# Routing of an eight-expert block computed inside the retention stage, group by group

### What is the reference?

```python
# x: (128, 64, 128), 8192 tokens of 128 channels
x = x + _L0_xattn_ref(_layernorm(x, axis=-1), ctx_1024, ctx_1024, Wq, Wk, Wv)   # retention
x = x + _L0_ffn_ref(_layernorm(x, axis=-1), Wg, W1, W2)                          # eight experts
...
# retention
qh = _xpos(q @ Wq); kh = _xpos(k @ Wk, inverse_scale=True); vh = v @ Wv
scores = jnp.einsum('bld,bmd->blm', qh, kh) * mask[None, :, :]
return scores @ vh
# eight experts
scores = xf @ Wg
topk_scores, topk_idx = jax.lax.top_k(scores, 2)
topk_probs = jax.nn.softmax(topk_scores, axis=-1)
...
y = jnp.einsum('ne,enc->nc', combine, eo)
```

### What does the change do?

`route` and the second set of statistics are gone. Their work becomes part of stage A's pipeline: a group whose retention output has been added is normalised, turned, scored, ranked and sent within the next steps of the same loop, which is now six steps deep and unrolled by four. The class `Router`, which stage D already used for its four-expert block, is generalised to two experts per token and called from stage A. The rows are normalised on ScalarE and not on VectorE. The two subtractions of the rounded parts per group move from GpSimd to VectorE. The four projections share three PSUM banks where they had four, so that the fourth projection takes the bank of the first once that is rotated; the bank gained holds the scores and the ranks of the router.

```diff
-def phase_a(m, k, dram):
+def phase_a(m, k, dram, moe):
...
-    bank_qk = k.bank[1:5]
+    bank_qk = k.bank[1], k.bank[2], k.bank[3], k.bank[1]
+    E, W, top = moe.E, moe.W, moe.top
+    router = Router(m, k, moe, k.bank[4][:, 0:GR * E], k.bank[4][:, 256:256 + (GR + 1) * E], 4)
+    row = m.sb("a_row", [P, 4, top, GR, W])
...
+            sp.wait_ge(router.made, router.TABLES + 1)
+            router.fill_spare(sp)
...
+            router.fill_ends(sp)
...
-            def step(s, odd):
-                rotate(s - 2, odd)
+            def take(t):
+                if not live(t):
+                    return
+                for r in range(GR):
+                    last = nc.vector.bn_stats(router.stats[:, r, :], k.x[:, bass.ds(t * GR + r, 1), :])
+                last.then_inc(router.norm_done.sem, 1)
+            def take_rest(t, b, j):
+                if not live(t):
+                    return
+                dve.wait_ge(projected.sem, projected.at(t - 2))
+                dve.wait_ge(rounded.sem, rounded.at(t, j + 1))
+                nc.vector.tensor_tensor(rest[:, b, j, :], (xT, zT)[j][:, b, :], high[:, b, j, :], ALU.subtract
+                                        ).then_inc(split.sem, 1)
+            def step(s, q):
+                odd = q % 2
+                rotate(s - 2, odd, 0)
+                rotate(s - 2, odd, 1)
+                router.place(dve, s - 6, (q - 6) % 4)
+                rotate(s - 2, odd, 2)
+                rotate(s - 2, odd, 3)
+                router.weigh(dve, s - 6, row[:, (q - 6) % 4, :, :, :])
                 mask(s - 3, 1 - odd)
+                take_rest(s - 1, 1 - odd, 0)
                 add(s - 3, 1 - odd)
-            pipelined(dve, 3, step)
+                dve.wait_ge(added.sem, added.at(s - 3))
+                take_rest(s - 1, 1 - odd, 1)
+                take(s - 3)
+                router.collect(dve, s - 3)
+                router.take_scores(dve, s - 5)
+                router.choose(dve, s - 5)
+                router.settle(dve, s - 3, r_normed)
+            pipelined(dve, 6, step, NG, 4)
+            router.plan_tiles(dve)
...
+                pe.wait_ge(r_copied.sem, r_copied.at(t - 4))
...
-                    pe.wait_ge(rotated.sem, rotated.at(t - 1, j + 1))
+                    if j == 0:
+                        pe.wait_ge(rotated.sem, rotated.at(t - 1))
+                    if j == 3:
+                        pe.wait_ge(rotated.sem, rotated.at(t, 1))
...
+            def turn_rows(t, q):
+                if not live(t):
+                    return
+                pe.wait_ge(r_normed.sem, r_normed.at(t))
+                pe.wait_ge(copied.sem, copied.at(t + 3))
+                for r in range(GR):
+                    last = nc.tensor.transpose(tiles(bank_t, r), row[:, q, 0, r, 0:C], k.ident[:, :])
+                last.then_inc(r_turned.sem, 1)
+            def step(s, q):
+                odd = q % 2
+                router.rank(pe, s - 6)
+                turn_rows(s - 5, (q - 5) % 4)
                 project(s - 2, odd, 0)
                 turn(s - 1, 1 - odd)
                 score(s - 3, 1 - odd)
+                if live(s - 5):
+                    pe.wait_ge(r_copied.sem, r_copied.at(s - 5))
+                    pe.wait_ge(router.placed.sem, router.placed.at(s - 6, 2))
+                router.score(pe, s - 5, rT)
                 project(s - 2, odd, 1)
                 turn_z(s - 1, 1 - odd)
                 project_v(s - 2, odd)
                 mix(s - 3, 1 - odd)
-            pipelined(pe, 3, step)
+            pipelined(pe, 6, step, NG, 4)
...
+            def norm_rows(t, q):
+                if not live(t):
+                    return
+                act.wait_ge(router.norm_done.sem, router.norm_done.at(t))
+                if not isinstance(t, int) or t >= 4:
+                    act.wait_ge(sent[q], (t - q) * (per // 4))
+                for r in range(GR):
+                    last = nc.scalar.activation(row[:, q, 0, r, 0:C], k.x[:, bass.ds(t * GR + r, 1), :], ACT.Identity,
+                                                bias=router.away[:, r:r + 1], scale=router.rstd[:, r:r + 1])
+                last.then_inc(r_normed.sem, 1)
+            def label_rows(t, q):
+                if not live(t):
+                    return
+                act.wait_ge(r_normed.sem, r_normed.at(t))
+                nc.scalar.copy(row[:, q, 1, :, 0:C], row[:, q, 0, :, 0:C])
+                for i in range(top):
+                    last = nc.scalar.activation(row[:, q, i, :, W - 1], router.result_row[:, group(t)], ACT.Copy,
+                                                bias=float(i))
+                last.then_inc(labelled.sem, 1)
+            def copy_rows(t):
+                if not live(t):
+                    return
+                act.wait_ge(r_turned.sem, r_turned.at(t))
+                act.wait_ge(router.scored.sem, router.scored.at(t - 1))
+                nc.scalar.copy(rT[:, :], bank_t[:, :]).then_inc(r_copied.sem, 1)
...
-            def step(s, odd):
+            def step(s, q):
+                odd = q % 2
+                copy_rows(s - 5)
+                norm_rows(s - 4, (q - 4) % 4)
                 norm(s, odd)
                 copy_turned(s - 1, 1 - odd)
+                router.guess(act, s - 3)
                 copy_v(s - 2, odd)
-            pipelined(act, 2, step)
+                label_rows(s - 4, (q - 4) % 4)
+                router.power(act, s - 5)
+            pipelined(act, 5, step, NG, 4)
...
-            split.start(pool)
-            def take_rest(t, b, j):
-                if not live(t):
-                    return
-                pool.wait_ge(projected.sem, projected.at(t - 2))
-                pool.wait_ge(rounded.sem, rounded.at(t, j + 1))
-                nc.gpsimd.tensor_tensor(rest[:, b, j, :], (xT, zT)[j][:, b, :], high[:, b, j, :], ALU.subtract
-                                        ).then_inc(split.sem, 1)
+            router.make_tables(pool)
+            def scatter(t, q, half):
+                if not live(t):
+                    return
+                if half == 0:
+                    pool.wait_ge(labelled.sem, labelled.at(t))
+                    pool.wait_ge(router.weighed.sem, router.weighed.at(t))
+                    pool.wait_ge(router.placed.sem, router.placed.at(t))
+                    pool.sem_inc(begun, 1)
+                for r in range(GR):
+                    pool.indirect_dma_start(moe.dram_rows[:, :],
+                                            bass.IndirectOffsetOnAxis(ap=router.index[q][:, half, r:r + 1], axis=0),
+                                            row[:, q, half, r, :], None).then_inc(sent[q], 16)
             def add_parts(t, b, j):
                 if not live(t):
...
                 nc.gpsimd.tensor_tensor(qk[:, b, j, :], part[:, 2 * j, :], part[:, 2 * j + 1, :], ALU.add
                                         ).then_inc(summed.sem, 1)
-            def step(s, odd):
+            def step(s, q):
+                odd = q % 2
                 for j in range(2):
-                    add_parts(s - 1, 1 - odd, j)
-                    take_rest(s, odd, j)
-            pipelined(pool, 1, step)
+                    add_parts(s - 2, odd, j)
+                    scatter(s - 6, (q - 6) % 4, j)
+            pipelined(pool, 6, step, NG, 4)
+            for q in range(4):
+                pool.wait_ge(sent[q], NG // 4 * per)
...
-def experts(m, k, moe, rows, up_dram, down_dram):
-    with ExitStack() as own:
-        mine = Machine(m.nc, own)
-        moe.base, moe.end = (mine.sb(f"part_{n}{moe.E}", [P, moe.E]) for n in ("base", "end"))
-        moe.fill_rows = mine.sb(f"fill_rows{moe.E}", [P, moe.E + moe.spare, GR, moe.W])
-        route(mine, k, moe, rows)
-        mine.clear()
-    run_tiles(m, k, moe, up_dram, down_dram)
-def phase_b(m, k, dram):
+def phase_ab(m, k, dram):
     moe = fresh("B")
     moe.dram_rows, moe.dst = dram["rows_b"], dram["results_b"]
     moe.tile_expert, moe.tile_row = (m.sb("tile_b_" + n, [1, moe.NT], mybir.dt.int32) for n in ("expert", "row"))
-    experts(m, k, moe, k.x, dram["L0_ffn_W1"], dram["L0_ffn_W2"])
+    constants(m, k, dram, "B")
+    router_loads = k.loads
+    with ExitStack() as own:
+        mine = Machine(m.nc, own)
+        constants(mine, k, dram, "A")
+        k.loads = k.loads + router_loads
+        statistics(mine, k, "A")
+        moe.base, moe.end = (mine.sb(f"part_{n}{moe.E}", [P, moe.E]) for n in ("base", "end"))
+        moe.fill_rows = mine.sb(f"fill_rows{moe.E}", [P, moe.E + moe.spare, GR, moe.W])
+        phase_a(mine, k, dram, moe)
+        mine.clear()
+    run_tiles(m, k, moe, dram["L0_ffn_W1"], dram["L0_ffn_W2"])
     combine(m, k, moe)
...
-def build(nc, dram, out, phases="ABCD"):
+def build(nc, dram, out, phases="ACD"):
```

More of the change, by code:

```diff
@@ L302, in _, with __init__, make_tables, iota @@
             prepare(nc, k, phase)
-def phase_a(m, k, dram):
+class Router:
+    def __init__(self, m, k, moe, bank_score, bank_rank, rings=2):
```

(182 more changed lines are left out.)

370 lines of the change are left out of this document (22 added, 348 removed).

### Where does the old version spend its time?

How to read it: one execution, slowest core, us unless ns; L and a number is a source line. 1 busy time by engine, 2 the same in 40 slices (tenths; PEclk the granted TensorE clock), 3 DMA queues, 4 the chain that set the end, 5 groups by cost and what they waited for, 6 DMA issues and landing times. The chain is left out here.

```text
span 1670.1 us, 32500 instructions
## 1 busy us (share of the span) xinstructions
PE 1169.8 (70%) x9338; PEld 896.7 (54%) x9338; DVE 1016.8 (61%) x3199; ACT 748.3 (45%) x1699; POOL 649.1 (39%) x621
## 2 busy tenths in 40 slices
PE   3995333078785005998998349998999987189995
PEld 2884222067664004777676215555555655178885
DVE  5777555245443344687888527888888886255662
ACT  3661111044332015777776225666656655144441
POOL 2774777647777510000000041233333433314443
PEclk9997555589998557999999669999999998589998
DMA  5112111566553530000000011111111110465550
GB/s 135 43 33 47 54 53 53 96 162 165 151 152 95 176 85 13 14 13 19 13 13 7 14 45 15 14 23 29 30 32 26 32 26 27 112 188 167 161 165 27
DMA packets 142796, 113.74 MB, mean 68 GB/s; under 512 B 31619, under 2 KB 132102, under 8 KB 142726
## 3 DMA queue, kind: packets, MB, share of 16 engines
q1 hardware_dynamic: 128134, 80.73, 19.5%
q0 software_dynamic: 14592, 32.17, 5.6%
HBM read 68.83 MB, written 39.82 MB: 65 GB/s over the span
## 5 line engine op out<-in xcount | busy, mean ns | idle before, releaser
L2282 POOL DMA_INDIRECT results_b<-tile_y,tile_index x156 | 156.0, 1000 | 71.2 <-issue 46.1
L2152 PE MATMUL bank<-tile_down,tile_hidden 128*128 128x128 f32 x1232 | 163.5, 277 | 0.2 <-issue 0.2
L2152 PEld LDWEIGHTS bank<-tile_down,tile_hidden 128*128 128x128 f32 x1232 | 158.4, 193 | 8.4 <-issue 0.3
L1578 ACT ACTIVATE d_prob<-d_prob 128x512 f32<-128x512 f32 x128 | 80.1, 626 | 153.7 <-DVE d_prob L1296 153.5
L1646 POOL MEMSET d_keys<- 128x8192 f32 x1 | 6.9, 6924 | 360.7 <-POOLq L259 360.7
L1882 POOL DMA_INDIRECT rows_b<-route_row,route_index x128 | 122.7, 959 | 49.9 <-issue 46.3
L2282 POOL DMA_INDIRECT out_dram<-tile_y,tile_index x76 | 80.5, 1059 | 135.6 <-DVE tile_y L2251 118.3
L2138 PE MATMUL bank<-tile_x_rest,tile_w_high 128*128 128x512 f32 x230 | 105.8, 460 | 16.3 <-DVE tile_x_rest L2234 11.5
L1447 PEld LDWEIGHTS bank<-ident,d_prob 128*128 128x128 f32 x512 | 55.2, 144 | 107.7 <-ACT d_prob L1578 64.7
L1447 PE MATMUL bank<-ident,d_prob 128*128 128x128 f32 x512 | 84.8, 289 | 26.7 <-ACT d_probT L1585 26.1
L2124 PE MATMUL bank<-ident,tile_rows 128*128 128x128 f32 x232 | 38.7, 292 | 84.8 <-DMA tile_rows<-rows_b 57.7
(11 more groups left out here) (305 smaller groups left out, 3216.5 us busy)
## 6 DMA issues: line engine op xcount, KB each, us to landing
tile_rows<-rows_b SPq DMA_DIRECT2D x39, 260.0 KB, 3.0
tile_rows<-rows_e SPq DMA_DIRECT2D x19, 514.0 KB, 4.1
tile_up<-L_ffn_expert_wv_dram SPq DMA_DIRECT2D x19, 512.0 KB, 3.4
combine_got<-results_b SPq DMA_DIRECT2D x16, 512.0 KB, 4.7
tile_up<-L_ffn_W_dram SPq DMA_DIRECT2D x39, 128.0 KB
tile_down<-L_ffn_W_dram SPq DMA_DIRECT2D x39, 128.0 KB, 2.4
tile_down<-L_ffn_expert_proj_dram SPq DMA_DIRECT2D x19, 256.0 KB, 2.8
x_rows<-x_dram SPq DMA_DIRECT2D x8, 512.0 KB, 7.2
```

The lines of the kernel that those rows point to most:

```text
L1578: nc.scalar.activation(prob[:, n % 4, :], prob[:, n % 4, :], ACT.Exp, scale=SCALE).then_inc(powered.sem, 1)
L2152: last = nc.tensor.matmul(tiles(bank_y[b], r), tiles(hidden[:, b, j, :], r), down_w[:, q, j, :], start=j == 0 and r == 0, stop=j == NK - 1 ...
L2282: pool.indirect_dma_start(moe.dst[:, :], bass.IndirectOffsetOnAxis(ap=index[q][r][:, 0:1], axis=0), y[:, q, r, :], None).then_inc(sent[q], 16)
```

### What were the times without the change?

| what | value |
|---|---|
| median of three executions | 1675.07 us (1668.33 to 1675.14) |
| the profiled execution, its own time | 1671.78 us |
| its span in the trace | 1670.1 us |
| busy over the span: TensorE, VectorE, ScalarE, GpSimd | 70%, 61%, 45%, 39% |
| mean granted clock of TensorE | 0.858 |
| stage A, first instruction of its loop to its last | about 26 to 141.7 us |
| statistics and routing, to the first load of the expert tiles | 141.7 to 333.1 us |

### What happened to the run time?

New time over old: 1.0227, so slower.

The fused kernel takes 1710.9 us (median of four executions, 1707.09 to 1715.75) against 1674.58 us: it is slower, with a ratio of 1.0227 (95% interval 1.0191 to 1.0263). The forecast was 1650 us, between 1622 and 1676.

What follows compares the result with a forecast made beforehand. VectorE's work plus waits was taken to set a 16.5 us step: start 72 us, ten steps 165, last transfers 66, end 5, so 308 us against 333, minus 25; kernel 1650 us, range 1622 to 1676.

Steps and rivals of the forecast that it cites:

- The step of 16.5 us: Fused loop: one step per group, VectorE's near 13 us plus 3.5 us of waits, between 15 and 18 us.
- 12.7 us for GpSimd: Fused loop, per group: eight transfers at 1.26 us and two additions at 1.285 us on GpSimd.
- 13 for VectorE: Fused loop, per group: 5.0 us stage A, 1.4 subtractions, 4.0 routing, some 2.5 moments, root and gaps.
- 3.5 us of waits: VectorE's waits per step: fourth projection needs the first's bank; scoring stands between place and that projection on TensorE.
- The 4 us for routing: VectorE's routing work per group in the fused loop: 20.44 us over four groups less the normalisation, 4.0 us.
- The first transfer was put at 72 us: Start of the fused stage: the first scatter can start near 72 us, before ten full steps of 165 us.
- 71 us, of GpSimd's transfers alone: End of the fused stage: the last six groups of transfers about 66 us and the end 5 us.
- a stage end at 308: Fused stage as a whole: ends at 308 us, where the separate stages ended near 333 us.
- The strongest way to a slower time: Fused stage: TensorE granted 0.50, step 21 us, stage end near 353, kernel 1695 us; slower by over 0.5%: chance 0.07.

### Why was the prediction wrong?

**The main cause.** The forecast was 1650 us, 25 less than before; the fused kernel took 1710.9 us, 36 more. Its fused stage is 37.7 us longer than the two stages were (first tile rows at 372.5 and not 334.8 us), mainly because its step takes 18.9 us per group, while the separate stages took 6.9 and 10.1 us, 17.0 in sum, so that fusing them saved nothing per group. VectorE and TensorE each run one ordered list, and the lists form a circle: VectorE goes from the addition to x to the end of the choice of experts (7.6 us) while TensorE idles 7.75 us at ranking (the products that number the tokens of each expert), its first operation; then TensorE goes from ranking to mixing (the last product of the retention), its last (10.6 to 11.7 us with what it waits for on the way), before the next addition can start. The data do not ask for this: the scores that the choice reads at 162.5 us were made at about 154 us, in the step before, and the choice only stands behind the addition in VectorE's list. No run placed it ahead. On top of the circle VectorE was held up by GpSimd, and the pipeline started late. Three edits without any change of the arithmetic show the parts: rearranging the two lists took the kernel from 1711 to 1692 us, moving two additions per group from GpSimd to VectorE took it to 1695, and loading z ahead of the spare rows (the padding that routing writes to HBM) to 1703. All three together gave 1674.8 us, the time of the kernel before.

**The step of 16.5 us was the wrong term; the bounds by engine held.** The forecast took 12.7 us for GpSimd and 13 for VectorE as floors and added 3.5 us of waits. In a step of 19.3 us of the fused kernel GpSimd was busy for 10.6 us, 13.0 with the gaps of 0.3 us behind its eight transfers, and VectorE for 13.9 us. Even the fullest, VectorE, idled 5.4 us of the step, so no engine's own work set it: a floor by engine isn't a time. The 3.5 us came from two waits named one by one, and not from following a group through both lists; the step was short by 2.4 us: over ten steps 24 us.

**VectorE's operations were sized beside the wrong neighbour.** The 4 us for routing came from the separate stage, where GpSimd issued only transfers (and the comparison read its scores from PSUM). Beside GpSimd's additions in the loop, a comparison that takes 0.19 us took 1.65, and a product that takes 0.23 took 1.10, each ending with the addition that ran on GpSimd (at 164.61 us beside 164.55, and at 172.93 beside 172.85): 2.3 us per step that the forecast left out. That VectorE's sum of 13 us still came near the 13.9 measured is luck: without the 2.3 us it was 11.6, so the rest had been put too high. With those additions on VectorE both operations fell back to 0.19 and 0.23 us, and the kernel gained 16 us in spite of 1.4 us more work per step. The Trainium skill, SBUF — State Buffer, section "Who interferes with whom", states that a VectorE instruction with two SBUF inputs contends with a GpSimd instruction that reads SBUF; by that rule, the trace agrees: both operations have two SBUF inputs, and a sum with one input in PSUM kept its 0.16 us within the same GpSimd addition.

**The start was forecast 30 us too early.** The first transfer was put at 72 us and came at 102.2. About 7 us of that were the first z, which stood in the queue behind the spare rows of routing; with z first the first transfer came at 95.0. Some 7 us more stand with the fill of those spare rows on GpSimd, which routing brought to the head of the stage: beside it VectorE's first operation took 6.74 us and not 0.43, and TensorE began at 33.8 and not at 26.4 us. No run took the fill away. The steps that fill the pipeline made up the rest: a first transfer at 72 us leaves them under 8 us each, while the fourth to the sixth, in which routing's operations join one by one, took 9.9, 12.8 and 17.2 us (their first rotary products start at 54.1, 64.0 and 76.8 us, and those of the seventh at 94.0). The transfer stands 8 us into its step.

**The end was short by 9 us.** From the tenth step to the end the forecast had 71 us, of GpSimd's transfers alone; it was 80, as the next group's transfers still came at the pace of the loop, 18.8 us later (291.2 and 310.0 us). The three parts, 30, 24 and 9, make the 63 us between a stage end at 308 and the 370.9 measured.

**The strongest way to a slower time was named, and with too small a weight.** The forecast's counter-case had a clock of 0.50 stretch the chain between VectorE and TensorE to a step of 21 us, 1695 us in all, within a chance of 0.07 for a slower kernel. The granted clock did fall, to 0.75 in the mean, and projections behind the idle time took 0.63 us and not 0.40. The Trainium skill, TensorE: Matmul & The Clock Gate, Part 1, says that the clock is set by how busy TensorE has been; the trace agrees, in that the slow products are those behind the idle time. The clock rides on the idle time that the circle makes, and its price can be estimated from rows. Two successive steps with the same products took 18.2 and 19.3 us, as the clock rose earlier in the first. In the longer one the first two projections took 2.7 us, where the next two took 1.5 at full clock, and turning x and the retention's scores took 2.3 us, where they took 1.3 in the shorter one. By these lengths the low clock costs some 2.2 us in the longer step and 1.1 in the shorter, an estimate that takes each of these products to be on the circle. That is 1 to 2 us of the 18.9, near the hold-up by GpSimd; no run removed it. Sixteen added products per step raised the mean clock from 0.75 to 0.85, but the projections behind them kept 0.63 us, and the time stayed at 1711.8 us. It does not replace the circle as a cause: with the lists rearranged the kernel gained 19 us while the mean clock fell to 0.68.

**Removing one named wait did not help.** With the first two projections ahead of ranking, VectorE's wait for them went, and the kernel took 1719 us: the wait came back as 3.5 us at the third projection, since the rest of the list stayed between ranking and mixing and ran at a lower clock (0.68). Only when more of the list left the circle did the time fall.

### What carries over to other kernels?

Before two stages are fused, follow one group once around through all ordered lists: if one engine's first operation waits for another's last, the step is the sum of the two stretches and not the longer of them, and the sum of the two old stages is the time to beat. Take an operation's length from a stretch with the same neighbour on GpSimd. And look at what the new stage puts ahead of the loads and the first operations that its first step needs.

### What did the runs show of the hardware?

- Small operations of VectorE with two SBUF inputs stopped while GpSimd added two SBUF tensors: the hold-up was 1.46 us on a comparison of 128x32 elements, 0.87 us on a product of 128x64, and after a reordering 1.2 us on a sum of 128x4 (1367 ns in the mean, 0.17 us in the fused kernel). The first two together cost VectorE 2.3 us per step, near the 2.57 us that GpSimd's two additions last. A sum of 128x8 with one input in PSUM took 0.16 us within such an addition.
- A conversion of 128x512 elements from SBUF to SBUF on VectorE took 6.74 us beside GpSimd's fill of 6.57 us, where the same conversion took 0.43 us in the kernel before, with no fill beside it.
- Work in TensorE's idle time was free: 3.74 us more products per step changed neither the step (18.9 us) nor the kernel's time. It didn't lift the clock of the products behind the rest of the idle time either.
